# A ring of three raw weight pieces, and later rounding and splitting of the last four, in the first block of an adaLN / Mamba-2 / FFN kernel

## The diff under test

The ring of raw pieces gets a third slot, and three pieces are loaded ahead. A slot's next load waits for the split of the piece three places before it. ScalarE rounds pieces 4 to 7 in turns 2, 6, 8 and 10 of the first block, where it did so in turns 0 to 3; VectorE splits them in turns 2, 6, 8 and 9, where it did so in turns 0 to 3. GpSimd's loads of the later modulation weights wait for five splits, where they waited for four.

```diff
+RAW = 3
...
-        raw = over("win_raw", [P, 2, KT, WP], tables_at)
+        raw = over("win_raw", [P, RAW, KT, WP], tables_at)
...
-        cwide = over("cwide", [P, KT, REPEATS], tables_at + 2 * KT * WP * 4)
+        cwide = over("cwide", [P, KT, REPEATS], tables_at + RAW * KT * WP * 4)
...
-                for i in range(2):
+                for i in range(RAW):
                     sp.dma_start(raw[:, i, :, :], w_in[:, :, piece(i)]).then_inc(sem(f"win_loaded{i}"), 16)
...
-                for i in range(2, NWP):
-                    sp.wait_ge(sem("win_low"), i - 1)
-                    sp.dma_start(raw[:, i % 2, :, :], w_in[:, :, piece(i)])\
-                      .then_inc(sem(f"win_loaded{i % 2}"), 16)
+                for i in range(RAW, NWP):
+                    sp.wait_ge(sem("win_low"), i - RAW + 1)
+                    sp.dma_start(raw[:, i % RAW, :, :], w_in[:, :, piece(i)])\
+                      .then_inc(sem(f"win_loaded{i % RAW}"), 16)
...
-                pool.wait_ge(sem("win_low"), TT)
+                pool.wait_ge(sem("win_low"), TT + 1)
                 for k in range(len(LATER_ROWS)):
                     load_wm(k)
...
-                        if isinstance(b, int) and b == 0 and t < NWP - TT:
-                            split_weights(TT + t)
+                        if isinstance(b, int) and b == 0 and t in (2, 6, 8, 9):
+                            split_weights(TT + (2, 6, 8, 9).index(t))
                         convolve(b, t)
...
-                            if j < NWP - TT:
-                                round_weights(TT + j)
+                            if j in (2, 6, 8, 10):
+                                round_weights(TT + (2, 6, 8, 10).index(j))
```

More of the change, by code:

```diff
@@ L454, in split_weights @@
                                           win_h[:, :, DIN - NH:DIN], ALU.subtract)
-                    dve.tensor_tensor(win_l[:, :, cols], raw[:, i % 2, :, 0:cols.stop - cols.start], win_h[:, :, cols],
+                    dve.tensor_tensor(win_l[:, :, cols], raw[:, i % RAW, :, 0:cols.stop - cols.start], win_h[:, :, cols],
                                       ALU.subtract)\
@@ L623, in round_weights @@
                 def round_weights(i):
-                    act.wait_ge(sem(f"win_loaded{i % 2}"), 16 * (i // 2) + 16)
-                    act.activation(win_h[:, :, piece(i)], raw[:, i % 2, :, :], ACT.Copy)\
+                    act.wait_ge(sem(f"win_loaded{i % RAW}"), 16 * (i // RAW) + 16)
+                    act.activation(win_h[:, :, piece(i)], raw[:, i % RAW, :, :], ACT.Copy)\
                        .then_inc(sem("win_high"), 1)
```

## The program it belongs to

```python
h = layernorm(x) * (1 + ca) + sa          # ca, sa, ga, sb, cb, gb = silu(c) @ w_mod
x = x + ga * mamba2(h, in_proj_w, ...)    # x is 2048 x 512
h = layernorm(x) * (1 + cb) + sb
x = x + gb * ffn(h)                       # gated, 2:4 sparse hidden, 512 -> 2048 -> 512

def mamba2(u):
    zxbcdt = u @ in_proj_w.T              # 512 -> 2320 columns: z 1024, xBC 1280, dt 16
    xBC = silu(causal_conv4(xBC)); dt = softplus(dt + dt_bias)
    ...                                   # chunked scan, gate by silu(z), norm, out-projection
```

## Where the time went without the edit

| | |
|---|---|
| median of 3 runs | 1088.9 us (1088.67 to 1088.98) |
| profiled execution, its own time | 1086.91 us |
| its span in the trace | 1085.3 us |
| TensorE busy | 1019.7 us (94%) |
| VectorE busy | 735.9 us (68%) |
| ScalarE busy | 434.6 us (40%) |
| granted TensorE clock, mean of the span | 0.978 |

### One profiled run, no edit

One profiled execution on the slowest core, in us unless ns is written; L12 is line 12 of the kernel. 1 busy time (PEld: TensorE's weight loads), 2 busy tenths in 40 slices (PEclk: granted clock), 3 DMA queues, 4 the chain that ended last, 5 costly groups with the idle time before them and its releaser, 6 DMA issues. The chain is left out here.

```text
span 1085.3 us, 14913 instructions
## 1 busy us (share of the span) xinstructions
PE 1019.7 (94%) x4885; PEld 806.2 (74%) x4885; DVE 735.9 (68%) x1142; ACT 434.6 (40%) x793; POOL 127.0 (12%) x178
## 2 busy tenths in 40 slices
PE   5799999998799999999678999999999999999998
PEld 3667788886477677667567888888888888888886
DVE  5873949485577877878455757476784758757466
ACT  3442535365557666766333323232231322323221
POOL 1100040000243344243100000000000000000000
PEclk8899999999799999999889999999999999999999
DMA  7652253314434433443750203021252501202001
GB/s 232 207 178 84 75 171 123 97 49 126 158 108 138 164 131 126 154 164 99 269 213 1 78 0 116 0 77 39 85 185 77 191 3 35 81 0 97 0 1 78
DMA packets 74767, 114.26 MB, mean 105 GB/s; under 512 B 5104, under 2 KB 46064, under 8 KB 74736
## 3 DMA queue, kind: packets, MB, share of 16 engines
q1 hardware_dynamic: 66176, 88.71, 25.0%
q0 software_dynamic: 8560, 25.17, 7.1%
HBM read 78.20 MB, written 35.65 MB: 105 GB/s over the span
## 5 line engine op out<-in xcount | busy, mean ns | idle before, releaser
L88 PE MATMUL ps<-gT_h,gu_h 128*128 128x512 f32 x512 | 200.9, 392 | 10.3 <-DVE gu_l L1563 6.8
L89 PE MATMUL ps<-gT_l,gu_h 128*128 128x512 f32 x512 | 200.4, 391 | 0.0
L90 PE MATMUL ps<-gT_h,gu_l 128*128 128x512 f32 x512 | 200.3, 391 | 0.0
L1631 DVE TENSOR_TENSOR hid<-sg,ps 128x512 f32<-128x512 f32 x64 | 43.8, 686 | 143.8 <-PE ps L90 95.6
L88 PE MATMUL ps<-hT_h,win_h 128*128 128x512 f32 (+1 forms) x288 | 118.5, 412 | 6.0 <-ACT xraw L639 5.9
L88 PEld LDWEIGHTS ps<-gT_h,gu_h 128*128 128x128 f32 x512 | 97.0, 190 | 31.4 <-issue 7.1
L90 PE MATMUL ps<-hT_h,win_l 128*128 128x512 f32 (+1 forms) x288 | 115.0, 399 | 0.0
L89 PE MATMUL ps<-hT_l,win_h 128*128 128x512 f32 (+1 forms) x288 | 114.7, 398 | 0.0
L90 PEld LDWEIGHTS ps<-gT_h,gu_l 128*128 128x128 f32 x512 | 96.9, 189 | 20.3
L89 PEld LDWEIGHTS ps<-gT_l,gu_h 128*128 128x128 f32 x512 | 97.0, 189 | 20.1
L1549 ACT ACTIVATE hs_h<-hid 128x512 fp32r<-128x512 f32 x64 | 39.6, 630 | 169.1 <-DVE hid L1608 92.9
(11 more groups left out here) (205 smaller groups left out, 1750.4 us busy)
## 6 DMA issues: line engine op xcount, KB each, us to landing
xz_scratch<-stage SPq DMA_DIRECT2D x72, 256.0 KB, 2.3
ffn_raw<-w_gu SPq DMA_DIRECT2D x32, 512.0 KB, 3.3
xz<-xz_scratch SPq DMA_DIRECT2D x16, 640.0 KB, 4.6
xz<-xz_scratch SPq DMA_DIRECT2D x16, 512.0 KB, 3.6
ffn_raw<-w_down SPq DMA_DIRECT2D x16, 512.0 KB, 4.2
win_raw<-w_in SPq DMA_DIRECT2D x8, 580.0 KB, 4.8
wm<-w_mod POOLq DMA_DIRECT2D x4, 1024.0 KB, 7.2
xres<-x SPq DMA_DIRECT2D x16, 256.0 KB, 2.9
```

The source lines that it names most:

```text
L88: pe.matmul(out, lh, rh, start=(start and i == 0), stop=False)
L89: pe.matmul(out, lh, rl, start=False, stop=False)
L90: last = pe.matmul(out, ll, rh, start=False, stop=(stop and i == n - 1))
L1631: dve.tensor_tensor(hid[:, j, :], sg[:, j % 2, :], up_bank[j % 2], ALU.mult)\
```

## Timing with the edit

| | before | after |
|---|---|---|
| median of 4 runs | 1088.81 us | 1080.01 us (1079.21 to 1081.31) |
| profiled execution, its own time | 1086.91 us | 1081.31 us |
| its span in the trace | 1085.3 us | 1079.7 us |
| TensorE busy | 1019.7 us | 1018.9 us |
| granted TensorE clock, mean of the span | 0.978 | 0.978 |

The account below looks back on a forecast made before the run. The prediction took TensorE's first-block stall behind ScalarE's last rounding as the bound: 5.9 us of idle time and 2.4 of half clock, 8.3 - 1.8 of new waits = 6.5 us gained, giving 1082.4 us, range 1080.2 to 1085.2.

Parts of the forecast that it names:

- ScalarE stands at the last raw piece and TensorE idles 5.87 us: First block: rounding the last raw piece holds up the evacuation TensorE needs until 50.01 us; removing this gains 5.9 us.
- The stall costs another 2.4 us of half clock: Product after the stall: twelve matmuls take 5.2 us at half clock instead of 2.8; these 2.4 us go too.
- 1.8 us are given back in new waits: First modulation rows: broadcast matmul waits about 2.5 us at about 59 instead of 0.96, the following row product a little longer.
- VectorE loses its 4.02 us wait for piece 3 and keeps the same work: VectorE, first block: the 4.02 us wait goes; per tile a 1.36 us split and 0.54 + 3 x 0.75 us convolution stay.
- No product should wait for a split: First block, TensorE: splits come in time; piece 4 is split at about 38 us, product 6 starts at 41.1.

Follow-up runs that it names:

- third slot alone: Changed kernel with roundings and splits back in turns 0 to 3, later modulation loads waiting for four splits as before: 1085.16 us, ratio 0.9955.
- the placement alone: Changed kernel with two raw slots instead of three (RAW = 2), later turns for roundings and splits kept: 1089.54 us, ratio 1.0003.

## Afterwards

### Why the prediction was right in direction and too small in size

The forecast was 1082.4 us (1080.2 to 1085.2), 6.5 us less than before; 1080.01 us was measured, 8.8 less.

**The main cause of the 8.8 us.** The change shortens VectorE's chain up to the convolution of tile 6 in the first block, by 7.8 us, so that TensorE no longer has to wait for it. That convolution ended at 61.38 + 2.33 = 63.71 us before and ends at 55.90 after. The timeline of before, VectorE's last wait ahead of a split, its convolution 6, and TensorE's last product for a modulation row in the first block:

```profile
49.51 1.37 DVE L455 TENSOR_TENSOR win_l<-win_raw,win_h 128x1160 fp32r<-128x1160 f32 x1 [1.95 <-ACT win_h L625]
...
61.38 2.33 DVE L432 SCALAR_TENSOR_TENSOR conv<-xraw,cw,conv 128x512 f32<-128x512 f32 x3
...
84.36 1.07 PE L756 MATMUL ps<-wm,cwide 128*32 128x512 f32 x8 [0.83 <-ACT modrow L621]
```

Behind convolution 6 stand, on ScalarE, the activation of tile 6, an affine step of the next block and the copy of a modulation sum, and only then can TensorE's broadcast matmul of that modulation row start ("the row" below; "the last row product" is the matmul at 84.36 us before, from which TensorE runs nearly without waits). The distance from the end of convolution 6 to that matmul was 2.6 us in the kernel before, after, and in each run in which ScalarE did not wait for a store and no added matmuls stood directly ahead of the row:

| what ran | convolution 6 ends | the row starts | TensorE idle ahead of product 7 / of the row | last row product | median |
|---|---|---|---|---|---|
| before | 63.71 | 66.31 | 5.87 / 0.96 | 84.36 | 1088.81 |
| after | 55.90 | 58.49 | none / 0.93 | 76.88 | 1080.01 |
| after, again | 56.60 | 59.19 | none / 0.86 | 77.58 | 1081.96 |
| third slot alone | 58.28 | 60.87 | none / 5.09 | 81.39 | 1085.16 |
| before, idle time filled with 24 matmuls | 64.86 | 67.46 | 0 / 3.07 | 87.12 | 1093.08 |
| before, last piece landing 3.8 us earlier | 62.08 | 64.67 | 1.55 / 5.46 | 85.08 | 1087.77 |

(us; the medians of before in the runs' own sessions were 1089.28 and, for the last line, 1087.69.)

TensorE has its own chain to the row, and it got shorter by the same 7.8 us: it was through with product 10 and ready for the row at 66.31 - 0.96 = 65.35 us before and at 57.56 after. So the stall had to go for the gain to be had, but it was not enough. In each of these runs TensorE was there first and waited for VectorE's chain. No run shows the other order.

Where the 7.8 us of VectorE come from: its own idle time ahead of splits (the subtractions that make the low part of a weight piece) goes, 6.0 us (4.02 ahead of piece 3, which the third slot lets load earlier, and 1.95 ahead of piece 7), and two of the four splits that stood ahead of convolution 6 now stand behind it. A split takes 1.28 us of VectorE's time from its start to the next instruction (51.71 to 52.99), so these are 2.6 us. Together 8.6 us; the first of the row of splits started 0.6 us later in this execution, and convolution 0 now waits 0.2 us for its evacuation. That leaves 7.8. The two deferred splits cost nothing where they went, since TensorE, not VectorE, sets the pace behind the row.

**"ScalarE stands at the last raw piece and TensorE idles 5.87 us", booked in full as gain: a true reading, a wrong bound. This is the step that failed.** The wait was real, and so was the half clock behind it. But with VectorE's chain as it was, the time would have been waited out at the modulation row. With the later modulation loads held back in the kernel before, the last piece was rounded at 44.47 us instead of 48.30 and the stall shrank to 1.55 us; the wait at the row grew to 5.46 us, and the time was 1087.77 against 1087.69 us. The row came 1.6 us earlier, as convolution 6 did, and the half clock behind the longer idle time took that back. The chain that set the time of the row ran through VectorE.

**"The stall costs another 2.4 us of half clock": wrong at that place.** With 24 matmuls put into the idle time, product 7 ran at full clock, and TensorE waited 3.07 us at the row instead of 0.96. The half clock cost nothing while VectorE set the pace. It costs its full size behind the row, where TensorE does: from the row to the last row product pass 18.1 us before and 18.4 after, but 20.5 with the third slot alone and 20.4 with the quicker last piece, where TensorE had idled over 5 us. Filling that idle time with matmuls brought it to 17.9. The Trainium skill, TensorE: Matmul & The Clock Gate, section "HAM oscillation — how this bites in real kernels", says that a wait that leaves TensorE idle long enough sends it back to the half clock for the work that follows. These traces agree (half clock behind 5.09, 5.46 and 5.87 us of idle time, not behind 0.96), and add that what this costs depends on who sets the pace afterwards.

**"1.8 us are given back in new waits": the term that was mis-sized.** The sum was 8.3 - 1.8 = 6.5 us. The wait at the row was expected to grow from 0.96 to 2.5 us and stayed at 0.93; only that of the following row product grew, from 1.35 to 1.74. Measured give-back: 0.4 us. The expected row time, about 59 us, was near (58.49), but TensorE was ready for it only at 57.56 us, where a wait of 2.5 us at 59 means 56.5. By the sum's own terms it would be 65.35 - 8.3 = 57.05; and in this execution product 6 started 0.7 us later than before (41.77 against 41.10), 0.6 of which was there at the first product of the projection (20.80 against 20.19). A longer wait would not have delayed the row either, since VectorE's chain sets it. So the first block gained 84.36 - 76.88 = 7.5 us where 6.5 were forecast. That the sum came out this close is luck: it counted 8.3 us on TensorE (stall and half clock), and VectorE's chain, which it left out, happened to lose 8.6 us, nearly the same.

**"VectorE loses its 4.02 us wait for piece 3 and keeps the same work": right, and undervalued.** The prediction named it and did not put it in the sum. It also left out the rest of the 6.0 us and the two splits moved behind convolution 6. Adding VectorE's chain up to the row, and TensorE's, and taking the later of the two would have given 7.8 us at the row.

**"No product should wait for a split": right.** TensorE's waits after show none on `win_l`; with the kernel run again there was one of 0.15 us, ahead of product 1, as in the kernel before.

**Both parts are needed.** With the third slot alone the time was 1085.16 us, ratio 0.9955: VectorE's idle time goes, but four splits still stand ahead of convolution 6, TensorE idles 5.09 us at the row and pays the half clock. With the placement alone it was 1089.54 us, ratio 1.0003: VectorE's 4 us wait stays, and SyncE, which takes its program in order, holds the stores of finished tiles behind a load that waits for a split now placed later; ScalarE waited 6.00 us for a free staging tile. With three slots the last load waits for split 4 instead of split 5, and the stores begin at 39.08 us, against 57.33 with the placement alone. The Trainium skill, PSUM — Partial Sum Buffer, section "Engine vs sequencer instructions", calls the queues of ScalarE, VectorE and GpSimd strictly first in, first out; the traces show the same of SyncE's DMA issues: with the placement alone tile after tile was finished from 36.95 us on, and no store was issued until the last load had been, at 57.33 us.

**The rest, from 7.5 to 8.8 us,** is within the interval of the measurement (6.8 to 11.0 us in the main comparison, 5.1 to 9.0 when the changed kernel ran again). In that second measurement the changed kernel took 1081.96 us, which lies inside the forecast range, so how far the forecast was too small is itself hardly clear of the noise. The 0.6 us of later start belong to the execution: VectorE's first split starts at 17.31 to 18.64 us in the eight traces, and at 18.41 in the one of before with the 24 matmuls, which run only later. The traces lose 1.9 us of the 7.5 behind the first block, 1.6 of them between 289 and 292 us of before, where the scan begins: matmul for matmul the same work runs there at a granted clock of 1.00 before (285 to 295 us) and meets one of 0.66 after (280 to 285 us). Not each execution loses this: the other three of the main comparison had a mean granted clock of 0.981 and spans of 1077.6 to 1078.4 us, against 0.978 and 1079.7 in the profiled one. Whether the clock at the start of the scan depends on the change was not settled.

### What to carry to other kernels

Before the longest idle time of the busiest engine is booked as gain, follow each engine's own program to the next point where they meet: add up the chain of the second engine to that point, and book only what the later of the two chains loses. An idle time with slack behind it moves when its cause is removed, and if it lands where TensorE sets the pace it brings the half clock along. When loads are deferred, look at what else stands behind them in the issuing engine's program.

### What the runs showed of the hardware that was not expected

- An idle time of 3.07 us was followed by matmuls at the half clock: the two matmuls of the row took 1.90 us, against 1.13 us when 0.96 us of idle time stood ahead of them. The last row product came 19.7 us after the row instead of 18.1.
- 24 or 20 matmuls of extra TensorE work, put into idle time of the first block, kept the clock up right there. The span behind the last row product was nevertheless longer: 1091.0 - 87.1 = 1003.9 us and 1086.5 - 80.5 = 1006.0 us, against 1000.9 before, 1002.8 after and 1001.3 with the third slot alone. The kernels do the same work there. But with the placement alone, which adds no matmuls, it was 1003.4 us too. In the three long ones the granted clock from 510 to 565 us was 0.81, 0.78 and 0.81, against 0.84 in the others. Whether the added matmuls have a part in it is open; executions of one kernel also differ by 2 us and more.
- Where TensorE comes out of the half clock at the start of the projection differs between executions: the granted clock from 20 to 30 us was 0.50 to 0.83 in the eight traces. It moved TensorE by 1.7 us up to product 6 between two kernels that had started that stage about 0.1 us apart (39.99 us with 0.83, 41.77 with 0.55), and with it the idle time at the row.
